# A two-layer graph network on one core: first tiles turned in other PSUM banks, a weight's blocks turned and split in one step, vector loads moved

**Profile.** The page is one execution under the profiler, slowest core; times in us unless marked ns, Lnnn a source line. Parts: engine busy times, 40 slices in busy tenths (PEclk is TensorE's granted clock), DMA queues, the critical chain, the costliest instruction groups (busy, mean ns, idle before and its releaser), DMA issues.

```text
span 2757.2 us, 41152 instructions
## 1 busy us (share of the span) xinstructions
PE 2712.4 (98%) x14424; PEld 2456.1 (89%) x14424; DVE 1629.1 (59%) x3358; ACT 700.9 (25%) x1135; POOL 175.3 (6%) x245
## 2 busy tenths in 40 slices
PE   8899999999999999999999999999999999999997
PEld 6899899998899998999979999889998899998896
DVE  4566565665666565656546565565555565655656
ACT  4233222332223332223322222112222122221121
POOL 5100000000000000000130000000000000000000
PEclk9999999999999999999999999999999999999998
DMA  6433223333223332234352222222222222222211
GB/s 160 89 81 96 81 67 78 82 91 87 76 70 82 80 96 80 66 79 100 69 125 59 62 55 66 57 68 51 63 63 56 67 59 61 54 67 57 68 41 60
DMA packets 561352, 204.82 MB, mean 74 GB/s; under 512 B 501664, under 2 KB 520096, under 8 KB 561312
## 3 DMA queue, kind: packets, MB, share of 16 engines
q1 hardware_dynamic: 543904, 200.09, 29.2%
q10 hardware_dynamic: 17408, 4.20, 1.0%
HBM read 123.99 MB, written 76.02 MB: 73 GB/s over the span
## 4 chain that ended last, share of the span: by engine, by line
PE 96%; DVE 2%; POOL 1%; ACT 1%; issue 1%; DMA 0%; ACTq 0%; DVEq 0%; POOLq 0%
PE pm L619 56%; PE pm L684 29%; PE pu L672 6%; PE pc L701 5%; POOL wt L599 1%; POOL wt L593 0%; DVE turned L834 0%; ACT wt L746 0%; DVE xstats L948 0%; ACT side L784 0%; DVE side L935 0%; DMA side<-in_x_dram 0%; DVE side L925 0%; DVE side L873 0%; DVE ht L804 0%
## 5 line engine op out<-in xcount | busy, mean ns | idle before, releaser
L619 PE MATMUL pm<-ht,wt 128*128 128x512 f32 (+1 forms) x7488 | 1615.2, 374 | 8.4 <-DVE gt L804 4.3
L619 PEld LDWEIGHTS pm<-ht,wt 128*128 128x128 f32 x7488 | 1320.8, 189 | 247.1 <-DVE gt L804 5.4
L684 PE MATMUL pm<-wt,ht 128*128 128x384 f32 x4608 | 817.6, 335 | 4.2 <-POOL wt L599 4.2
L684 PEld LDWEIGHTS pm<-wt,ht 128*128 128x128 f32 x4608 | 799.4, 188 | 4.8 <-DVE gt L804 2.8
L804 DVE TENSOR_TENSOR gt<-pm,gt 128x512 fp32r<-128x512 f32 x384 | 265.3, 691 | 749.8 <-ACT gt L758 746.7
L758 ACT CAST gt<-pm 128x512 fp32r<-128x512 f32 x384 | 224.8, 585 | 1083.0 <-PE pm L619 1082.3
L804 DVE TENSOR_TENSOR hl<-pm,hl 128x384 fp32r<-128x384 f32 x256 | 141.3, 552 | 184.4 <-ACT hl L763 182.8
L763 ACT CAST hl<-pm 128x384 fp32r<-128x384 f32 x256 | 122.8, 480 | 498.6 <-PE pm L684 498.6
L672 PEld LDWEIGHTS pu<-gt,ht 128*128 128x128 f32 x1536 | 210.8, 195 | 9.6
L672 PE MATMUL pu<-gt,ht 128*128 128x256 f32 x1536 | 214.3, 282 | 0.0
L586 POOL TENSOR_TENSOR col<-col,powers 128x1 f32<-128x1 f32 x128 | 71.1, 555 | 1935.7 <-DVE col L919 1935.6
(11 more groups left out here) (70 smaller groups left out, 781.1 us busy)
## 6 DMA issues: line engine op xcount, KB each, us to landing
side<-in_x_dram SPq DMA_DIRECT2D x126, 384.0 KB, 3.3
h_dram<-side SPq DMA_DIRECT2D x124, 384.0 KB, 2.4
rows<-h_dram SPq DMA_DIRECT2D x496, 96.0 KB, 3.0
out_dram<-side SPq DMA_DIRECT2D x62, 384.0 KB, 2.5
mask<-in_adj_dram SPq DMA_DIRECT2D x32, 128.0 KB, 2.5
ebd<-us ACTq DMA_DIRECT2D x64, 64.0 KB, 2.2
side<-in_L_gnn_W_right_dram SPq DMA_DIRECT2D x9, 384.0 KB, 3.8
side<-in_L_gnn_W_lin_dram SPq DMA_DIRECT2D x36, 96.0 KB, 3.1
```

Of the source, the lines that this page charges most:

```text
L619: last = nc.tensor.matmul(pm[:, k % M_BANKS, t0 * P:t1 * P], wt[:, lr, a, kc, oc * P:(oc + 1) * P], ht[:, kc, t0:t1, b, :], start=(kc == 0 ...
L684: last = nc.tensor.matmul(pm[:, j % M_BANKS, 0:HALF], ht[:, kc, t, a, :], wt[:, LIN, b, kc, half * HALF:(half + 1) * HALF], start=(n == 0) ...
```

**Old kernel.**

- Median of three runs: 2763.11 us (2758.79 to 2763.54)
- The profiled execution: 2759.22 us, span 2757.2 us
- TensorE busy: 2712.4 us, 98% of the span
- VectorE, ScalarE, GpSimd busy: 59%, 25%, 6%
- DMA: 204.82 MB, 30% of 16 engines' span
- Move of attention (`ebd<-us`), issue to landing: 2.2 us (median of 64)
- Mean granted clock of TensorE: 0.995 of full speed

**Computes.**

```python
m_left = jnp.einsum('bsh,oh->bso', h, W_left[l])
m_right = jnp.einsum('bsh,oh->bso', h, W_right[l])
u_left = jnp.einsum('bih,bjh->bij', h, m_left) / temper
u_right = jnp.einsum('bih,bjh->bij', h, m_right) / temper
u = u_left * adj_tri + u_left * diag_mask + u_right * jnp.swapaxes(adj_tri, 1, 2)
delta_exp_u = jnp.exp(u) * adj
attention = delta_exp_u / (jnp.sum(delta_exp_u, axis=2, keepdims=True) + 1e-10)
h_lin = jnp.einsum('bsh,oh->bso', h, W_lin[l]) + b_lin[l]
ctx = jnp.matmul(attention, h_lin)
h = jax.nn.relu(_layer_norm(ctx, ln_a[l], ln_b[l]))
```

**Modification.** Three edits. In `P`, tiles 1 and 2 are turned in the banks of `pu`, which the scores use later; only tile 3 waits for tile 0's banks. In the first part's list, V00 comes ahead of X2. The transpose of each block of the third weight moves into the step of its cast and split: one block per projection, `M 4` to `M 9` in the first part (before, it was spread over `M 3` to `M 10`), and `M 5` to `M 10` at the change of layer, where the block's steps and the V steps also come ahead of the A, C and F steps of the same projection (before, behind them). And the first layer's three vectors are loaded in the first part: ln_a and ln_b behind `M 4` and `M 6`, b_lin behind the last transpose.

```diff
-        extra[k] = extra.get(k, []) + more
+        extra[k] = more + extra.get(k, [])
...
-    first = [("X", 0, 1), ("X", 1, 1), ("N", 0, 1), ("N", 1, 1), ("P", 0), ("X", 2, 1), sides[0], ("P", 1), ("N", 2, 1),
+    first = [("X", 0, 1), ("X", 1, 1), ("N", 0, 1), ("N", 1, 1), ("P", 0), sides[0], ("X", 2, 1), ("P", 1), ("N", 2, 1),
...
-    for k, more in {3: "t0", 4: "w0", 5: "t1", 6: "w1 t2", 7: "w2 t3", 8: "w3 t4", 9: "w4 t5", 10: "w5"}.items():
-        extra[k] = extra.get(k, []) + third(more)
+    for i in range(6):
+        extra[i + 4] = extra.get(i + 4, []) + third(f"t{i} w{i}")
...
-    for k, more in {5: "t0", 6: "w0 t1", 7: "w1 t2", 8: "w2 t3", 9: "w3 t4", 10: "w4 t5 w5"}.items():
-        late[k] = third(more)
+    for i in range(6):
+        late[i + 5] = third(f"t{i} w{i}")
...
+        def p_bank(t, half):
+
+            return pu[:, 2 * (t - 1) + half, 0:HALF] if t in (1, 2) else pc[:, half, 0:HALF]
...
-            def load_vectors(layer):
-                for i, v in enumerate((b_lin, ln_a, ln_b)):
-                    sp.dma_start(vec[:, i, :], v[layer:layer + 1, :].to_broadcast([P, H])).then_inc(vec_loaded, 16)
+            def load_vector(layer, i):
+                v = (b_lin, ln_a, ln_b)[i]
+                sp.dma_start(vec[:, i, :], v[layer:layer + 1, :].to_broadcast([P, H])).then_inc(vec_loaded, 16)
...
+                        elif w_stage(i)[0] == 2:
+                            load_vector(0, 0)
+                    if first < 0 and kind == "M" and step[1] in (4, 6):
+                        sp.wait_ge(c_full, 2 * TILES)
+                        load_vector(0, step[1] // 2 - 1)
...
-                            load_vectors(1)
-                if first < 0:
-
-                    sp.wait_ge(c_full, 2 * TILES)
-                    load_vectors(0)
+                            for i in range(3):
+                                load_vector(1, i)
...
-                            pe.wait_ge(c_clear, 2 * t + half - 1 + C_BANKS)
+                            if t == 3:
+                                pe.wait_ge(c_clear, half + 1 + C_BANKS)
...
-                                last = nc.tensor.transpose(pc[:, half, j * P:(j + 1) * P], row[:, kc * P:(kc + 1) * P],
-                                                           ident)
+                                last = nc.tensor.transpose(p_bank(t, half)[:, j * P:(j + 1) * P],
+                                                           row[:, kc * P:(kc + 1) * P], ident)
```

More of the change, by code:

```diff
@@ L727, in walk @@
                             act.wait_ge(c_full, 2 * t + half + 1)
-                            nc.scalar.copy(ht_half(t, half, HI), by_graph(pc[:, half, 0:HALF])).then_inc(p_hi, 1)
+                            nc.scalar.copy(ht_half(t, half, HI), by_graph(p_bank(t, half))).then_inc(p_hi, 1)
                     elif kind == "EP":
@@ L824, in walk @@
                             dve.wait_ge(p_hi, 2 * t + half + 1)
-                            low_part(ht_half(t, half, LO), by_graph(pc[:, half, 0:HALF]),
+                            low_part(ht_half(t, half, LO), by_graph(p_bank(t, half)),
                                      ht_half(t, half, HI)).then_inc(c_clear, 1)
```

**Outcome.** New time over old: 0.9936, so faster.

| | before | after |
|---|---|---|
| Median of 4 runs each | 2762.91 us (2758.79 to 2763.54) | 2743.61 us (2743.16 to 2746.83) |
| Ratio | | 0.9936, interval 0.9924 to 0.9947 |
| Span of the profiled execution | 2757.2 us | 2741.7 us |

The kernel became 0.64% faster.

A forecast was written before the change was run, and what follows sets the result against it. TensorE, busy 98% of the span, was taken as the bound, leaving only its idle microseconds to win. 1.4 + 2.7 + 0.2 + 6.6 + 6.1 = 17.0 us off the median 2763.1 gave 2746.1 us, range 2740 to 2754.

The forecast's parts named there:

- Second half step: At the start, projection 0's second half step begins at 20.6 instead of 22.03: 1.4 us, bounds 0.6 to 2.5.
- Projections to first H step: End of first projections: TensorE's wait for the third weight's last split goes, scores ending at 72.7; 2.7 us.
- Group 0's H steps: Group 0's first steps, behind the first projections: a further 0.2 us gained.
- Attention's move: Group 0's first contexts: moving the vectors' loads removes the wait and the clock's fall; 6.6 us, other bound nothing.
- Change of layer, to group 16's start: Third weight's blocks ahead of C or F: group 16 starts at 1436.1 instead of 1442.19; 6.1 us, bounds 5.1 to 7.0.
- the lock that the 128x1 row pointed at: Start: GpSimd's V00 split blocks VectorE's small two-SBUF-input addition; first matmul at 13.9, gaining 0.6 instead of 1.5 us.
- rival (c): Group 0's attention move stays slow because row loads fill the engines; 6.6 us stay, 2752.7 us; chance 0.10.
- the chain of 1407.1, 1410.9, 1415.2, 1421.9, 1428.6, 1432.35: Change of layer: predicted transpose times of third-weight blocks 0 to 5, with the last split ended at 1436.05.
- the tightest cover: First projections: projection 9's split done by 65 to 67, needed at 67.7; failure costs about 1 us.
- What is late next here: nothing of TensorE's: First projections: with the blocks in one step, no new TensorE wait; tile 2's row load leaves at 58.8 as before.
- part 3: First part: vectors' loads moved to about 39, 51 and 66, away from group 0's attention move; 6.6 us.
- Rival (b): Before group 16: the clock falls in the remaining 2.2 us idling, costing 2.8 us; 2748.9 us; chance 0.11.

The follow-up runs named there:

- b1_xbehind: Changed kernel with tile 2's statistics (X2) behind tile 1's split (P1) on VectorE; 2743.92 us, 0.9937.
- a2_vec: Kernel before with only the loads of the first layer's three vectors moved; 0.9993, span 2756.9 us.
- a1_start: Kernel before with only tiles 1 and 2 turned in pu and V00 ahead of X2; 0.9993, span 2756.0 us.
- c_small: Changed kernel with GpSimd splitting only 8 of each 128 columns of the third weight at the change of layer, giving wrong low parts; 2739.55 us, 0.9920.
- a3_first: Kernel before with only the third weight's blocks in one step each in the first part; 0.9991, span 2759.2 us.
- b2_n1ahead: Changed kernel with group 1's tile 1 normalizing (N1) right behind projection 6, ahead of its blocks, in the first part; 2742.34 us, 0.9932.
- best2: Changed kernel with b2_n1ahead's order, F3 behind projection 11 at the change of layer, and b_lin's load behind the last row's step; 2737.50 us, 0.9915.
- after_again: Changed kernel run once more without any edit, against the kernel before; 2743.74 us, 0.9941.
- a4_change: Kernel before with only the new order at the change of layer; 0.9977, span 2750.8 us.
- b3_behind: Changed kernel with block and V steps behind C, F and A again at the change of layer, each block still in one step; 2748.79 us, 0.9953.

**Why the prediction was right, point by point.**

It said 2746.1 with a range of 2740 to 2754; measured were 2743.6. By its own steps, in the spans:

| step | forecast | measured |
|---|---|---|
| Second half step | 1.4 | 1.23 (22.03 to 20.80) |
| Projections to first H step | 2.7 | 2.85 (B) |
| Group 0's H steps | 0.2 | -1.42 (C) |
| Attention's move | 6.6 | 6.73 (D) |
| Change of layer, to group 16's start | 6.1 | 6.10 (93.90 to 87.80) |
| Clock behind that wait | 0 | -1.56 |
| End of the kernel | 0 | 1.57 |
| Sum | 17.0 | 15.5 |

That the sum comes so near is partly luck: the fall of the clock and the shorter end of the kernel, neither of them forecast, cancel to 0.01 us, and the end isn't the change's. The missing 1.5 us are those of C.

**Right, and shown.** The start went by the lock that the 128x1 row pointed at: 13.85 for 13.9, and b1_xbehind took the lock away and got the first matmul earlier. a2_vec showed that the vectors, and not the rows, made the attention's move slow; rival (c) fell. The 6.6 us are the trace of before's: a1_start, with the same loads, pays 1.8. For the change of layer the chain of 1407.1, 1410.9, 1415.2, 1421.9, 1428.6, 1432.35, moved by the 9.4 us that the first part had gained, gives 1397.7, 1401.5, 1405.8, 1412.5, 1419.2, 1423.0; the six transposes began at 1397.38, 1401.28, 1405.69, 1412.26, 1418.84, 1422.73. It held since it counted the exclusion: it wrote 1 us for F2, and its times for F3 hold some 1.5; the traces have 1.4 in each, and in c_small, with short splits, nothing. The Trainium skill (SBUF — State Buffer, Who interferes with whom) has it that VectorE without a second SBUF input doesn't contend with GpSimd outside its two-port modes; the trace of b1_xbehind agrees, with a split of 1.02 us from PSUM beside a running one on GpSimd.

**Mis-sized: what is late next in the first part.** The prediction had tile 2's row load leave at 58.8 "as before" and called the split of projection 9 the tightest cover, with 1 us to lose. It left at 61.51, in the main since block 4's four loads, behind ln_b, took 4.93 us to issue, where the others before it took 2.7 to 2.9. Projection 9's split ended at 67.88, and the two last steps took 8.62 us instead of 8.35: 0.3 us. The failure that cost more was one projection further: tile 3's row load left at 70.98 and landed at 75.7, and projection 11's split stood behind it. C became 1.42 us longer where 0.2 of gain were written. The step "What is late next here: nothing of TensorE's" was worked out for the blocks' loads alone, and left out that part 3 puts three vectors into the queue that it counts on. a3_first, with the blocks moved and no vector, has no wait; a2_vec, with the vectors moved and no block, waits 1.65 us. b2_n1ahead and best2 are remedies: SP's order gave 0.2 to 0.8 us back, b_lin's place 0.9.

**Rival (b), a fall of the clock before group 16,** happened in the traces of after, after_again and b1_xbehind, and not in those of a4_change and b2_n1ahead, behind the same wait of 2.38 or 2.39 us. Its price was 1.6 us, not 2.8: the level came back within some 4 us. (2.8 us were paid in a3_first, behind a wait of 3.88.) The Trainium skill (TensorE: Matmul & The Clock Gate, What's actually happening) has activity release the throttled default; in these traces the level rose again with matmuls running, which agrees. It fell in the wait in b1_xbehind, and 0.6 us behind its end in after and after_again. What decides whether a given wait of 2.4 us is hit is not in these runs.

**The base.** I took 17.0 off the median of 2763.1, which was one of three runs. The forecast was off by 2.5 us, and the base was high by about as much: 49 later runs of before have medians of 2760.1 to 2760.5, off which 17.0 would have given some 2743.3. That this comes so near is partly luck, as C was 1.6 us worse than forecast, and the trace of before was 2 to 3 us more favourable at the change of layer than those of three kernels with the same order.

**What to carry to other kernels.**

Where engines walk one written list, a moved step is to be followed through each queue up to its DMAs: the wait that the change made new, 1.42 us, and the 7.13 us of b3_behind came from loads behind loads in SP's queue. A step of VectorE with two SBUF inputs is to be costed with GpSimd's whole operation where the two can meet, and one that reads PSUM is not. Loads that nobody needs soon should stand neither where a small transfer is waited for nor ahead of one that is; the vectors' move took 1.8 to 6.7 us off D and put 0.8 to 1.8 on C, of which b_lin's second one, in best2, gave 0.9 back.

**What the runs showed of the hardware.**

A wait costs more than its length: before group 16, with waits of 2.4 to 7.1 us, the clock was found at 0.50 in seven of ten traces, in the wait or just behind it, at a price of 1.4 to 2.8 us on 36 matmuls of 384 columns (7.93 to 9.30 us instead of 6.51). It came behind a wait of 1.78 us too, in a1_start, where they took 8.08, and 6.68 in the trace of before. But a fall that another wait follows is free: step 11 at 7.08 us and a wait of 2.42 ended as a step of 4.42 and a wait of 5.62 did, within 0.5 us. A profiled execution can therefore flatter or wrong a stage by 2 to 3 us, and waits should be added up to the point at which everybody waits, not one by one.
